# Loads of X for tiles 1 to 13 issued on ScalarE's DMA queue instead of SyncE's

### Which function is being tuned?

```python
def reference(r_initial, r_X, L0_rec_alphas, L0_rec_bias):
...
    def _L0_rec_ref(initial, X, alphas, bias):
        import jax, jax.numpy as jnp
        import numpy as np
        B, D = (16384, 2048)
        scale = X @ alphas
        return initial * scale + X + bias
```

### What was edited?

ScalarE, once it has copied bias, runs a loop over tiles 1 to 13 and issues there both halves of X, each when the mixes of the same half of the tile before are done. SyncE's loop now ends one pass earlier and has only initial and the store. The first tile's transfers stay on SyncE's queue, and for the last two tiles SyncE issues all, in the order of before. Sizes, buffers and the work of the other engines are the same.

```diff
--- before.py
+++ after.py
@@ -90,6 +90,7 @@
         def _(sp):
 
 
+
             def load_x(n, h):
                 sp.dma_start(x_halves[:, h], tile_of(X, n)[:, half(h)]).then_inc(x_loaded[h], DMA_DONE)
 
@@ -109,25 +110,27 @@
 
             sp.wait_ge(bias_spread, BANKS)
             load_init(1, 1)
-            wait_mixes(0, 0)
-            load_x(1, 0)
-
-
             wait_mixes(0, 1)
             store(0, 0)
-            load_x(1, 1)
-
-            with sp.Fori(1, PASSES) as k:
+
+            with sp.Fori(1, PASSES - 1) as k:
                 for s in range(SLOTS):
                     n = k * SLOTS + s
-                    wait_mixes(k * SLOTS + (s - 1), 0)
-                    load_x(n, 0)
 
                     sp.wait_ge(stored[s], k * DMA_DONE)
                     load_init(n, s)
                     wait_mixes(k * SLOTS + (s - 1), 1)
-                    load_x(n, 1)
                     store(k * SLOTS + (s - 1), (s - 1) % SLOTS)
+
+            for s in range(SLOTS):
+                n = LAST - SLOTS + 1 + s
+                wait_mixes(n - 1, 0)
+                load_x(n, 0)
+                sp.wait_ge(stored[s], (PASSES - 1) * DMA_DONE)
+                load_init(n, s)
+                wait_mixes(n - 1, 1)
+                load_x(n, 1)
+                store(n - 1, (s - 1) % SLOTS)
 
             for first, after in LAST_PIECES:
                 sp.wait_ge(mixes_done, LAST * ROWS + after)
@@ -216,6 +219,11 @@
                 act.wait_ge(bias_spread, b + 1)
                 nc.scalar.copy(bias_all[:, b * BANK:(b + 1) * BANK],
                                products[:, b * BANK:(b + 1) * BANK]).then_inc(bias_ready, 1)
+            with act.Fori(1, TILES - SLOTS) as n:
+                for h in range(HALVES):
+
+                    act.wait_ge(mixes_done, n * ROWS + (h + 1) * HALF_ROWS - ROWS)
+                    act.dma_start(x_halves[:, h], tile_of(X, n)[:, half(h)]).then_inc(x_loaded[h], DMA_DONE)
```

### What does the profiler show before the change?

The page is one execution under the profiler, slowest core; times in us unless marked ns, Lnnn a source line. Parts: engine busy times, 40 slices in busy tenths (PEclk is TensorE's granted clock), DMA queues, the critical chain, the costliest instruction groups (busy, mean ns, idle before and its releaser), DMA issues.

```text
span 936.7 us, 964 instructions
## 1 busy us (share of the span) xinstructions
PE 14.0 (1%) x16; PEld 5.1 (1%) x16; DVE 792.9 (85%) x449; ACT 3.6 (0%) x5; POOL 287.1 (31%) x68
## 2 busy tenths in 40 slices
PE   5000000000000000000000000000000000000000
PEld 2000000000000000000000000000000000000000
DVE  2989899998897888978889798896988979889793
ACT  1000000000000000000000000000000000000000
POOL 1323333331233312333123332133321333213330
DMA  9999999999999999999999999999999999999998
GB/s 404 448 402 440 438 420 420 435 444 439 425 427 430 448 425 439 423 434 442 434 420 432 435 437 439 442 413 437 449 420 437 442 416 441 445 425 430 427 439 355
DMA packets 9539, 402.68 MB, mean 430 GB/s; under 512 B 1073, under 2 KB 1089, under 8 KB 1089
## 3 DMA queue, kind: packets, MB, share of 16 engines
q1 hardware_dynamic: 9504, 402.66, 99.6%
q10 hardware_dynamic: 34, 0.02, 0.0%
HBM read 268.45 MB, written 134.22 MB: 430 GB/s over the span
## 4 chain that ended last, share of the span: by engine, by line
DVE 46%; DMA 46%; issue 4%; PE 1%; DVEq 1%; SPq 0%; ACT 0%
DMA x_halves<-in_r_X_dram 46%; DVE products L173 18%; DVE init_tiles L191 15%; DVE x_halves L178 13%; PE alphas_all L145 1%; PE products L149 1%; DVE scales L173 1%; DVEq L41 0%; DMA init_tiles<-in_L_rec_alphas_dram 0%; DVEq L160 0%; SPq L94 0%; ACT bias_all L217 0%; DVEq L183 0%; SPq L104 0%; DVEq L185 0%
## 5 line engine op out<-in xcount | busy, mean ns | idle before, releaser
L204 POOL TENSOR_TENSOR x_halves<-x_halves,bias_all 128x2048 f32<-128x2048 f32 x64 | 286.9, 4503 | 621.6 <-DVE scales L173 621.6
L173 DVE CUSTOM_DVE_ANT_0 products<-x_halves,alphas_all 128x2048 f32<-128x2048 f32 x128 | 293.8, 2296 | 82.8 <-DMA x_halves<-in_r_X_dram 63.1
L191 DVE SCALAR_TENSOR_TENSOR init_tiles<-init_tiles,scales,x_halves 128x2048 f32<-128x2048 f32 x128 | 292.4, 2346 | 46.1 <-DMA init_tiles<-in_r_initial_dram 43.8
L178 DVE TENSOR_TENSOR x_halves<-x_halves,bias_all 128x2048 f32<-128x2048 f32 x64 | 203.9, 3225 | 0.0
L173 DVE DVE_READ_ACCUMULATOR2_ANT scales<- 128x1 f32 x128 | 17.9, 140 | 0.0
L145 PE MATMUL alphas_all<-init_tiles,ones 1*128 1x512 f32 x8 | 7.2, 1072 | 2.4 <-DMA init_tiles<-in_L_rec_alphas_dram 2.4
L149 PE MATMUL products<-init_tiles,ones 1*128 1x512 f32 x8 | 7.0, 1056 | 0.0
L149 PEld LDWEIGHTS products<-init_tiles,ones 1*128 1x128 f32 x8 | 2.7, 332 | 4.2 <-issue 3.6
L145 PEld LDWEIGHTS alphas_all<-init_tiles,ones 1*128 1x128 f32 x8 | 2.5, 325 | 5.5 <-issue 5.5
L217 ACT COPY bias_all<-products 128x512 f32<-128x512 f32 x4 | 2.3, 585 | 11.5 <-PE products L149 11.5
L217 ACT ACT_TABLE_LOAD x1 | 1.3, 1283 | 1.9 <-issue 1.9
## 6 DMA issues: line engine op xcount, KB each, us to landing
x_halves<-in_r_X_dram SPq DMA_DIRECT2D x32, 4096.0 KB, 29.5
out_dram<-init_tiles SPq DMA_DIRECT2D x1, 4096.0 KB, 29.4
out_dram<-init_tiles SPq DMA_DIRECT2D x2, 2048.0 KB, 13.5
init_tiles<-in_r_initial_dram SPq DMA_DIRECT2D x16, 29.0
out_dram<-init_tiles SPq DMA_DIRECT2D x15, 51.7
init_tiles<-in_L_rec_alphas_dram ACTq DMA_DIRECT2D x1, 8.0 KB
init_tiles<-in_L_rec_bias_dram ACTq DMA_DIRECT2D x1, 8.0 KB, 7.0
```

What stands on the lines that cost most here:

```text
L173: nc.vector.tensor_tensor_reduce(out=products[:], in0=x_halves[:, h, r], in1=alphas_all[:], scale=1.0, scalar=0.0, op0=ALU.mult, op1=ALU.a ...
L178: nc.vector.tensor_tensor(x_halves[:, h, r], x_halves[:, h, r], bias_all[:], ALU.add).then_inc(shifted[h][r], 1)
L191: nc.vector.scalar_tensor_tensor(out=row, in0=row, scalar=scales[:, h, r:r + 1], in1=x_halves[:, h, r], op0=ALU.mult, op1=ALU.add).then_in ...
L204: nc.gpsimd.tensor_tensor(x_halves[:, h, r], x_halves[:, h, r], bias_all[:], ALU.add).then_inc(shifted[h][r], 1)
```

### How long did it take before?

| | before |
|---|---|
| time, median of 3 | 938.46 us |
| time of the profiled execution | 938.53 us |
| span in its profile, first to last instruction | 936.7 us |
| moved by DMA | 402.68 MB, mean 430 GB/s |
| read from and written to HBM | 268.45 MB and 134.22 MB |
| VectorE busy | 85% of the span |
| GpSimd busy | 31% of the span |
| granted TensorE clock | 1.0 |

### What did the forecast say?

The prediction took transfers to bound the kernel, with SyncE's queue filling 99.6% of the DMA engines' time. It summed 938.5 + 0 for bytes + 13 x about 0.1 us of uncovered gap = 940 us, range 934 to 957 us.

### Faster or slower?

Run time went up by 3.6%.

| | before | after |
|---|---|---|
| time, median of 6 runs | 938.38 us | 971.29 us (968.20 to 977.87) |
| span of the profiled execution | 936.7 us | 966.4 us |
| moved by DMA, mean rate | 402.68 MB, 430 GB/s | 402.68 MB, 417 GB/s |
| VectorE's waits for X / for initial, in all | 63.1 / 43.8 us | 135.2 / 0 us |

The changed kernel takes 1.0358 times as long, with a 95% interval from 1.0341 to 1.0376: 33 us more. The forecast was 940 us. The runs of the changed kernel lie 10 us apart, those of before 0.4 us.

What follows compares the result with a forecast made beforehand.

Steps and rivals of the forecast that it cites:

- a block costs the same whatever runs beside it: Each tile's six 4 MB blocks: 9.7 us apiece, load or store; no byte removed, so 0 us added for bytes.
- At 99.6% busy there is little room: DMA engines, filled 99.6% by SyncE's queue: a better transfer rate could gain 0.5% at most, or 934 us.
- The gap at the landing of a store: SyncE's queue empty until initial starts: ScalarE's X covers it, leaving about 0.1 us uncovered in each of 13 tiles.
- The shares of the queues: Engines taking rows in turn, 32 KB of X against 64 KB: X gets a third of the time, its third of bytes.
- The way to slower: Queues share by equal bytes, both empty about 2 us at store landings in 13 tiles: 965 us; chance of slower 0.35.
- The way to faster: Loads and stores in flight together move at a better rate: 0.5% at most, or 934 us; chance of faster 0.17.

### Why was the prediction wrong?

The time came out at 971.29 us, 3.6% above the kernel before, where no change was the likeliest case and 957 us the upper end.

- **The step that failed: a block costs the same whatever runs beside it.** The sum counted no cost for the bytes, since 4 MB took 9.7 us on one queue, load or store. But that queue carried one direction at a time, so its profile had no row of a load beside a store. The change puts X's second half beside a store in 13 tiles, and in all but the first of them both slowed down, in two of them most (the slow tiles below). Main cause, with numbers: the changed kernel took 32.9 us more than the kernel before; with the stores of both replaced by loads of the same size on the same queue, it took 8.5 us more. So 24.4 us, three quarters, are there only when stores are under way beside the loads. In a kernel of transfers alone the rate was 428 GB/s with both kinds in turn on one queue, 437 with loads on both queues, and 353 with stores beside loads.
- **"At 99.6% busy there is little room" was right for a gain and misleading for a loss.** A busy share says that packets are under way, not how fast they are. The changed kernel's DMA share is 98.9%, and 22.7 of the profiled execution's 29.7 extra us are packets that took longer: of those of 64 KB, half took 2.42 us as before, and the slowest one in twenty over 2.9 us.
- **The gap at the landing of a store was covered, as forecast.** The prediction held that X would fill the time in which initial waits for the store. Around ten issues of initial, between 227 and 771 us, the engines lacked a packet for less than 0.2 us in all. With X and the stores together on ScalarE's queue and initial alone on SyncE's, the same wait cost nothing: 938.30 us against 937.80 for the kernel before.
- **What ran dry was another place, unforeseen.** From 3 us before to 6 us after each of eleven issues of a store between 190 and 793 us, engines lacked a packet for 4.6 us in all, up to 1.38 us each: some engines have finished their part of X's first half and of initial, and the next store and X wait for VectorE's last mix. It is the larger part of the 7.0 us without packets, and part of the 8.5 us that two queues of loads cost.
- **The shares of the queues were right.** The forecast was that rows go in turn, so that X gets a third of the bytes while both queues are under way. Then 4 MB of X need 8 x (1.21 + 2.42) = 29.0 us on each engine; in a tile of the changed kernel they took 34.76 us from issue to landing, the start and slower packets on top. This made VectorE wait for X alone (135.2 us, and none for initial), which was not on the path, as said. By the Trainium skill, page "DMA: Bandwidth & Descriptors", section "Queues, rings and completion order", each engine goes round the queues it has work for; the trace agrees: in that tile the store's 8 MB took from 429.30 us to 466.20 us and X's 4 MB, issued 0.14 us after it, landed 2.0 us ahead of it.
- **The way to slower was named with the wrong mechanism.** Equal shares of bytes and both queues empty for 2 us at every landing of a store were to give 965 us. The time is near that by luck, as neither happened.
- **The way to faster, a better rate with both directions in flight, had the wrong sign.** That case does the harm. In the first tile both together moved 432 GB/s, in an ordinary one 425 and in one of the two slow ones 374, where the kernel before moved 434 from 400 to 700 us.

The same page, section "Issuing engines are not separate DMA queues", says that issuing from several engines saves only issue time, because the 16 DMA engines are shared. For loads alone the runs agree within 8.5 us. With stores beside loads, a second queue was not neutral but cost 33 us here, and 85 us when X and initial stayed on one queue and all stores but the last two tiles' went to the other.

Left open: why the mix costs so much less in some tiles than in others. With a store beside half of X in each of 13 tiles of the changed kernel, its first tile moved 432 GB/s while both were under way, an ordinary one 425 and a slow one 374; with all stores on ScalarE's queue it was 377 in the first tile and 356 in a later one, and the transfers alone fell to 353. One thing goes with it in the traces: where the first packet of X starts ahead of the store's first, the loss is large (the two slow tiles, by 1.6 and 2.5 us; all 14 stores of the kernel with the stores on ScalarE's queue; the transfers alone), and where the store's starts first, it is small or nothing (the other 11 tiles, by 1.3 to 3.1 us). No run changed that order alone, so that it is the reason is not shown. The two slow tiles are 63.9 and 64.6 us long from store to store, the first 58.1 us, as long as before the change, and the ordinary ones 59.6 to 60.1 us. So one or two more such tiles would make up the 5 to 10 us by which some runs of the changed kernel are longer, an estimate from these lengths; those runs have no trace. Whether HBM or the way between it and SBUF is where loads and stores meet was not tried either.

### What carries over to other kernels?

Where transfers bound a kernel, one queue in a good order keeps loads and stores apart, and that order is worth time. Before a transfer is moved to a second queue, ask what will run beside it: loads beside loads cost 8.5 us here (0.9%), and loads beside stores 3.6 to 9%. If two queues are wanted, put a store behind the loads that would otherwise run beside it, and judge by GB/s at a full DMA share, not by the share.

### What was unexpected of the hardware?

- Stores beside loads move 353 GB/s where the same bytes in turn on one queue move 428: a 64 KB packet takes 3.08 us on average instead of 2.42 us, though the DMA share is 1.00 in both.
- The loss falls on both sides: with the stores alone on ScalarE's queue, 64 KB packets of stores took 2.835 us instead of 2.418, and 32 KB packets of X 1.340 us instead of 1.213. Those of initial, which hardly met a store, took 2.420 us.
- The same pair of transfers, the first tile's store and the next tile's second half of X, moved 432 GB/s with the store on SyncE's queue and X on ScalarE's, and 377 GB/s with the queues exchanged. So loads and stores side by side can be slow and need not be.
- The same bytes on two queues, split 54 to 46, took 938.30 us against 937.80 on one, with most stores running while no load was under way.
